# Turning the attention output of each pair of heads with transposing DMAs instead of TensorE transposes

### What does this kernel compute?

```python
xn = layernorm(x)
q, k, v = (einsum('ntc,hdc->nhtd', xn, w) for w in (w_q, w_k, w_v))
a = softmax(where(causal, -inf, einsum('nhtd,nhsd->nhts', q, k) / 8), axis=3)
y = einsum('nhts,nhsd->nthd', a, v).reshape(n, t, -1)        # 8 x 512 x 1024
s = einsum('btd,dm->btm', xn, Win) + bin_
h = relu(s[..., None] * W1 + b1)
g = einsum('btmh,mh->btm', h, W2) + b2
out = x + y @ w_o + (einsum('btm,md->btd', g, Wout) + bout)
```

### What was edited?

Job Y is taken out of the table of jobs (it stays for the last pair of the last batch). ScalarE rounds y32 in SBUF to y_hi, GpSimd subtracts to make y_lo, and SyncE issues two transposing DMAs for each pair, of 128 x 512 float16 each, into yT. Job O waits for these DMAs, the second y_norm of the same buffer waits for y_lo, and y_high waits for the DMAs of two pairs before.

```diff
--- before.py
+++ after.py
@@ -61,8 +61,6 @@
         found = []
         if place == 0 and not (last and slot + 4 >= PAIRS):
             found.append(("K", slot + 4))
-        if place == 3 and not (first and slot == 0):
-            found.append(("Y", slot - 1))
         if (slot, place) == (3, 2) and not last:
             found.append(("X", 0))
 
@@ -137,6 +135,16 @@
 
         done = listing(False, last)
         return base - len(done) + done.index(("O", 1))
+
+    def o_job(n, first, which):
+
+        return job_base(n, first) + listing(first, False).index(("O", which))
+
+    def yT_free(n, p):
+
+        if p < 6:
+            return o_job(n - 1, n == 1, p // 3) + 1
+        return o_job(n, False, -1) + 1
 
     def v_jobs_done(n, first, pair):
 
@@ -209,6 +217,8 @@
         p_lo = sb("p_lo", [P, 2, CH * 512], f16)
         rden = sb("rden", [P, 2, TT], f32)
         y32 = sb("y32", [P, 2, TT, P], f32)
+        y_hi = sb("y_hi", [P, 2, TT, P], f16)
+        y_lo = sb("y_lo", [P, 2, TT, P], f16)
         yT = sb("yT", [P, PAIRS, 2, T], f16)
         fs = sb("fs", [P, HALF], f32)
         ft = sb("ft", [P, HALF], f32)
@@ -255,6 +265,9 @@
         pv_done = sem("pv_done")
         rden_done = sem("rden_done")
         y32_done = sem("y32_done")
+        y_hi_done = sem("y_hi_done")
+        y_lo_done = sem("y_lo_done")
+        y_turned = [sem(f"y_turned{b}") for b in range(2)]
         ffn_step = sem("ffn_step")
         pool_on = sem("pool_on")
         sp_on = sem("sp_on")
@@ -330,6 +343,17 @@
                     sp.dma_start(stack[0:D, s, Q_MX:K_MX + 1, h, :], qk[r, b, QH:KL + 1, :]).then_inc(mx_in[s], 16)
 
 
+            def turn_y(n, p):
+                g = PAIRS * n + p
+                if positive(n):
+                    sp.wait_ge(job_done, yT_free(n, p))
+                    sp.sem_inc(sp_on, 1)
+                for a, (part, ready) in enumerate(((y_hi, y_hi_done), (y_lo, y_lo_done))):
+                    sp.wait_ge(ready, g + 1)
+                    sp.sem_inc(sp_on, 1)
+                    sp.dma_start_transpose(yT[:, p, a, :].rearrange("p (i t) -> p i t", t=P),
+                                           part[:, p % 2].rearrange("p i d -> p (i d)")).then_inc(y_turned[p % 2], 16)
+
             def maxima(g, p):
                 sp.wait_ge(mrow_done, g + 1)
                 sp.sem_inc(sp_on, 1)
@@ -360,6 +384,8 @@
                                 sp.wait_ge(job_read, k + 1)
                                 sp.sem_inc(sp_on, 1)
                                 sp.dma_start(out[before].rearrange("(i p) c -> p i c", p=P), res[:, :, :]).then_inc(out_in, 16)
+                        if c == 2 and not (first and slot == 0):
+                            turn_y(n if slot else n - 1, (slot - 1) % PAIRS)
 
             def epilogue():
                 for kind, which, k, _, _ in numbered_epilogue():
@@ -396,6 +422,13 @@
                 pool.wait_ge(p_hi_done, CH * g + c + 1)
                 pool.sem_inc(pool_on, 1)
                 pool.tensor_tensor(p_lo[:, p % 2, s], p32[:, p % 2, s], p_hi[:, p % 2, s], ALU.subtract).then_inc(p_lo_pool, 1)
+
+
+            def y_low(g, p):
+                b = p % 2
+                pool.wait_ge(y_hi_done, g + 1)
+                pool.sem_inc(pool_on, 1)
+                pool.tensor_tensor(y_lo[:, b], y32[:, b], y_hi[:, b], ALU.subtract).then_inc(y_lo_done, 1)
 
 
             def ffn(n, u):
@@ -426,6 +459,8 @@
                             p_low(PAIRS * n + slot, slot, CH - 1)
                         if c - 1 in LOW_POOL and not (last and slot + 1 >= PAIRS):
                             p_low(PAIRS * n + slot + 1, slot + 1, c - 1)
+                        if c == 1 and not (first and slot == 0):
+                            y_low(PAIRS * n + slot - 1, slot - 1)
                         for u in ffn_at(slot, c):
                             if u == 0 and not first:
                                 pool.wait_ge(job_done, at["O", -1] + 1)
@@ -485,6 +520,13 @@
                     act.wait_ge(pv_done, 2 * (g - 1))
                 nc.scalar.activation(p_hi[:, p % 2, c * 512:(c + 1) * 512], p32[:, p % 2, c * 512:(c + 1) * 512],
                                      ACT.Copy).then_inc(p_hi_done, 1)
+
+
+            def y_high(g, p):
+                act.wait_ge(y32_done, 2 * g + 2)
+                if positive(g - 1):
+                    act.wait_ge(y_turned[p % 2], 32 * (g // 2))
+                nc.scalar.activation(y_hi[:, p % 2], y32[:, p % 2], ACT.Copy).then_inc(y_hi_done, 1)
 
 
             def hidden(n, u, s_read):
@@ -533,6 +575,8 @@
                             exp(g, p, c)
                         for job in table[slot, c]:
                             high(n, *job)
+                        if c == 1 and not (first and slot == 0):
+                            y_high(g - 2, p)
                         for u in ffn_at(slot, c):
                             hidden(n, u, at["F", 0] + 1 if u == 0 else None)
                     if run:
@@ -656,6 +700,8 @@
             def y_norm(g, p, h):
                 src, b = y_bank[h][:, 0:TT * VW].rearrange("p (i d) -> p i d", d=VW), p % 2
                 dve.wait_ge(pv_done, 2 * g + h + 1)
+                if positive(g - 1):
+                    dve.wait_ge(y_lo_done, g - 1)
                 V.reciprocal(rden[:, h, :], src[:, :, D]).then_inc(rden_done, 1)
                 dve.wait_ge(rden_done, 2 * g + h + 1)
                 V.tensor_tensor(y32[:, b, :, h * D:(h + 1) * D], src[:, :, 0:D],
@@ -766,7 +812,13 @@
                         last = nc.tensor.transpose(dst[:, i * P:(i + 1) * P], y32[:, which % 2, i, :], id32[:, :])
                 elif kind == "O":
                     pairs = O_PAIRS[which]
-                    pe.wait_ge(job_read, y_read)
+                    g = PAIRS * (n - 1 if which < 0 else n) + pairs[-1]
+                    last_pair = g == PAIRS * NB - 1
+                    for p in range(g - 1, g + 1):
+                        if p == g and last_pair:
+                            pe.wait_ge(job_read, y_read)
+                        else:
+                            pe.wait_ge(y_turned[p % 2], 32 * (p // 2 + 1))
                     for p in pairs:
                         s = slice(p * C, (p + 1) * C)
                         last = three(dst[:, :], w_hi[:, 3, s], w_lo[:, 3, s], yT[:, p, 0, :], yT[:, p, 1, :],
@@ -882,7 +934,6 @@
                         for j in table[slot, c]:
                             job(n + 1 if j[0] == "X" else n, first, *j,
                                 x_read=at["X", 0] + 1 if j[:2] == ("Q", PAIRS) else None,
-                                y_read=at["Y", O_PAIRS[j[1]][-1] - PAIRS * (j[1] < 0)] + 1 if j[0] == "O" else None,
                                 o_read=at["O", -1] + 1 if j[0] == "R" else None)
                         if not (last and slot + 3 >= PAIRS):
                             approx(n, slot + 3, c)
```

### What did one profiled run look like?

How to read it: one execution, slowest core, us unless ns; L and a number is a source line. 1 busy time by engine, 2 the same in 40 slices (tenths; PEclk the granted TensorE clock), 3 DMA queues, 4 the chain that set the end, 5 groups by cost and what they waited for, 6 DMA issues and landing times.

```text
span 665.3 us, 21461 instructions
## 1 busy us (share of the span) xinstructions
PE 609.0 (92%) x7312; PEld 419.8 (63%) x7312; DVE 594.0 (89%) x1949; ACT 552.6 (83%) x1107; POOL 457.5 (69%) x521
## 2 busy tenths in 40 slices
PE   2468999999999999999999999999999999999784
PEld 1125676677757776677766776677767776677452
DVE  5787999999989999999999999999999999889732
ACT  3238898889989898889988899889988899789771
POOL 3005697758876697658876598658876598668871
PEclk9669999999999999999999999999999999999996
DMA  9442443244323443344334343343334343433100
GB/s 256 99 95 50 97 95 80 69 97 114 83 66 93 96 105 77 79 96 97 84 80 97 89 101 76 90 98 90 85 84 97 81 102 77 96 90 95 28 1 17
DMA packets 67597, 58.28 MB, mean 88 GB/s; under 512 B 8608, under 2 KB 67104, under 8 KB 67488
## 3 DMA queue, kind: packets, MB, share of 16 engines
q1 hardware_dynamic: 67488, 56.91, 35.7%
HBM read 4.32 MB, written 2.10 MB: 10 GB/s over the span
## 4 chain that ended last, share of the span: by engine, by line
DVE 46%; PE 39%; issue 7%; SPq 3%; POOL 2%; ACT 1%; DMA 0%; DVEq 0%; POOLq 0%; ACTq 0%
DVE approx L634 14%; PE job L731 13%; PE score L731 10%; PE y L731 8%; DVE qk L604 5%; DVE y L661 4%; PE approx L731 4%; DVE mx L634 4%; DVE v_lo L598 4%; DVE yT L607 4%; DVE p_lo L654 3%; DVE mx L641 3%; PE job L766 2%; SPq L294 1%; SPq L310 1%
## 5 line engine op out<-in xcount | busy, mean ns | idle before, releaser
L398 POOL TENSOR_TENSOR p_lo<-p,p_hi 128x512 f16<-128x512 f32 x256 | 308.1, 1208 | 141.9 <-ACT p_hi L486 141.9
L634 DVE CUSTOM_DVE_ANT_0 approx<-approx,maskb 128x512 f32<-128x512 f32 (+3 forms) x512 | 242.6, 506 | 24.3 <-PE approx L731 22.1
L479 ACT ACTIVATE p<-score 128x512 f32<-128x512 f32 x320 | 194.1, 607 | 55.3 <-PE score L731 50.7
L731 PE MATMUL score<-stack 128*128 128x512 f16 (+7 forms) x1024 | 223.2, 302 | 0.5 <-ACT p L479 0.4
L486 ACT ACTIVATE p_hi<-p 128x512 f16<-128x512 f32 x320 | 205.9, 644 | 1.7
L731 PE MATMUL y<-v_hi,p_hi 128*128 128x65 f16 x1280 | 149.8, 195 | 6.2 <-POOL p_lo L398 4.2
L731 PE MATMUL y<-v_lo,p_hi 128*128 128x64 f16 x1280 | 150.0, 194 | 0.0
L731 PE MATMUL y<-v_hi,p_lo 128*128 128x65 f16 x1280 | 149.9, 193 | 0.0
L731 PEld LDWEIGHTS y<-v_hi,p_hi 128*128 128x128 f16 x1280 | 120.1, 98 | 25.7 <-POOL p_lo L398 6.0
L731 PE MATMUL approx<-stack 128*128 128x512 f16 (+3 forms) x512 | 123.2, 303 | 9.6 <-DMA stack<-qk 6.2
L731 PEld LDWEIGHTS y<-v_lo,p_hi 128*128 128x128 f16 x1280 | 118.7, 98 | 8.0
(11 more groups left out here) (78 smaller groups left out, 968.5 us busy)
## 6 DMA issues: line engine op xcount, KB each, us to landing
stack<-qk SPq DMA_DIRECT2D x384, 128.0 KB, 2.4
xs<-x_dram SPq DMA_DIRECT2D x8, 256.0 KB, 5.7
out_dram<-res SPq DMA_DIRECT2D x8, 256.0 KB, 2.6
stack<-mrow SPq DMA_DIRECT2D x64, 2.0 KB
w_raw<-wqT_dram SPq DMA_DIRECT2D x1, 512.0 KB, 3.8
w_raw<-wkT_dram SPq DMA_DIRECT2D x1, 512.0 KB, 6.3
w_raw<-wvT_dram SPq DMA_DIRECT2D x1, 512.0 KB, 7.1
w_raw<-wo_dram SPq DMA_DIRECT2D x1, 512.0 KB, 8.5
```

The source lines that it names most:

```text
L398: pool.tensor_tensor(p_lo[:, p % 2, s], p32[:, p % 2, s], p_hi[:, p % 2, s], ALU.subtract).then_inc(p_lo_pool, 1)
L479: nc.scalar.activation(p32[:, p % 2, c * 512:(c + 1) * 512], score_bank[(CH * p + c) % 2][:, :], ACT.Exp, scale=SCALE).then_inc(exp_done, 1)
L634: last = V.tensor_tensor_reduce(src[:, at:at + w], src[:, at:at + w], maskb[:, T - w:T], 1.0, LOWEST, ALU.add, ALU.max, mx[:, b, h * TT + ...
L731: return nc.tensor.matmul(o, l, r, start=start, stop=stop)
```

### How long did it take before?

| | |
|---|---|
| median of 3 runs | 665.25 us (664.42 to 668.27) |
| the profiled execution | 667.12 us, span 665.3 us |
| TensorE (PE) busy | 609.0 us, 92% |
| VectorE (DVE) busy | 594.0 us, 89% |
| ScalarE (ACT) busy | 552.6 us, 83% |
| GpSimd (POOL) busy | 457.5 us, 69% |
| packets of DMA queue q1, share of 16 engines | 35.7% |
| chain that ended last | DVE 46%, PE 39%, issue 7% |

### What was expected?

TensorE and VectorE, taking turns, were taken to set the pace; 0.65 us less work per pair, counted as 0.4 us for 63 pairs, gave 665 - 25 = 640 us. It predicted 641 us, range 622 to 705 us.

### Did it help?

New time over old: 1.0126, so slower.

The changed kernel takes 674.64 us (median of 4 runs, 672.32 to 675.21), the one before 666.0 us. The ratio is 1.0126, with a 95% interval of 1.0108 to 1.0144: slower by 1.3%, 8.6 us.

The account below looks back on a forecast made before the run.

Parts of the forecast that it names:

- The gain: In each pair, TensorE and VectorE lose about 0.65 us of work; 0.4 us counted for 63 pairs, 25 us in all.
- stands close behind: In each pair, ScalarE's work comes to 8.2 us, near that of TensorE and VectorE, so less gain is counted.
- The step that failed first: In each pair, GpSimd gains one 1.2 us subtraction and comes to about 7.7 us of the pair's 8.9.
- The second step that failed: At job O: if a transpose costs like a copy, job O comes about a slot after its last transpose is issued.
- The rival that was named: Transposes holding SyncE or DMA engines 3 us or more delay q, k and maxima copies: about 750 us; slower 0.35.

### Why was the prediction wrong?

The forecast was a gain of 25 us, 641 us in all, with a chance of 0.57 for faster. The changed kernel took 674.6 us, 8.6 us more than the one before. A batch is eight slots, one for each pair of heads; job O is the output projection, which reads the turned result yT; p_lo and y_lo are low parts that GpSimd makes by subtraction.

**Main cause.** The change takes work off TensorE and VectorE, and the gain from that is real, but two new dependences cost more. With both taken away (the output projection reads an older pair, and y_lo is not made) the kernel took 647.8 us against 665.9 for the one before, a gain of 18.1 us. With y_lo put back on GpSimd alone it took 661.8 us, 14.0 us more; with the wait for the last pair's transposes put back as well it took the measured 674.6 us, 12.9 us more. These prices hold in this order; what y_lo costs with the wait in place was not measured.

**The gain** was forecast as 0.4 us for each of 63 pairs, since ScalarE "stands close behind". The step was right in kind and mis-sized: with both costs away a batch takes 73.1 us instead of 75.3, 2.2 us less where 0.4 us for each slot makes 3.2. The gain is 0.3 to 0.5 us in five slots and nothing in slots 2 to 4 together, which took 27.11 us before and 27.11 us then. In those three slots ScalarE was busy for 26.99 us before and for all 27.11 us then. On the mean it had a little room (64.1 of 70 us); there it had none.

**The step that failed first** is the sentence on GpSimd, that it "gains one subtraction of the size of p_lo, 1.2 us, and comes to about 7.7 us" of the 8.9 us of a pair. The sum allowed for it only in taking 0.4 us of gain instead of 0.65. The subtraction did take 1.25 us. But these are means, and from a stretch of short slots: a batch takes 75.3 us, 9.4 us a pair and not 8.9, and GpSimd had 7.0 us of work in it. Above all, no slot is the mean one: the FFN puts three units into slots 2 and 3, two into slots 1 and 4 to 7 and none into slot 0. With y_lo, GpSimd's records fill 9.36 of 10.19 us in slot 3 and 9.66 of 10.13 in slot 4, where before it had 8.44 of 8.99 and 8.35 of 9.46 us. Over slots 2 to 4 its 24.0 us and three times 1.25 us make 27.7 us, an estimate, where the slots had 27.1 us. There TensorE waits 3.0 us for p_lo in two slots. Over the whole run it waits 29.3 us for p_lo, against 4.2 before; leaving out y_lo brings this from 31.0 to 17.4 us (both with the older pair), so about half of the rise has another cause, which stays open. The slack that GpSimd has in slots 0 and 1 is of no use to it, since p_lo can't be made ahead of the scores. The rows of before had shown 51.5 of 70 us, a share that hid this.

**The second step that failed** is "job O comes about a slot after its last transpose is issued". A transpose does cost about as a copy does, as was assumed: it lands in 2.4 us, and holds SyncE for 1.2 us against 0.6. But the prediction did not ask when it is issued. SyncE works through its list in order, and the seven issues for the stacked operands come first. In one batch y_lo was ready at 364.4 us, the issue of its transpose began at 368.3, and TensorE was ready for job O at 369.3, one us after the issue and not a slot; it stood until 370.9. In the six steady batches it waited 0.5 to 1.6 us, and slot 1 was 8.83 us plus that wait in each of them, 9.94 us on the mean; with the older pair it was 8.67 us. Those 1.3 us for each batch make 7.6 of the 12.9 us, and slot 1 of the last batch 1.7 more. That the order of SyncE's list makes the transpose late is read from the trace; no run with another order was made.

**The rival that was named**, a transpose that holds SyncE or the DMA engines for 3 us or more and so delays the copies, did not come about. Two transposes for each pair raised the share of the DMA queue from 35.7% to 48.6% and took 2.4 us of SyncE's time, and with the transposes left out and the wait away, a batch took 74.85 us against 74.83 with them. So the chance of 0.35 for slower stood on a way that wasn't the one, and it is luck that the measured time lies within the range of 622 to 705 us, whose upper end that rival had set. The loss came from waiting for the two new producers, not from their use of the DMA engines.

**What was tried to get the gain** shows how tight the neighbours are. Moving the output projection of the last pair two places later gave back 3.0 us of 12.9: the wait for the transpose went, but the FFN's first unit then waited for this job, 0.8 us, and slot 1 stayed at 9.84 us. Making y_lo on VectorE in that kernel was 10.6 us slower than on GpSimd, 682.2 us. How a version would do that evens out GpSimd's slots, or issues the transposes ahead of the copies, was not tried.

### What carries over to other kernels?

When work moves to an engine with a share of free time, read its busy time in each slot of the period and not the mean: GpSimd was 74% busy before, but 8.4 of 9.0 us in one slot of eight, and its work no longer fitted into the slots around it. Do the same for the engine that stands close behind the full ones: ScalarE was 92% busy on the mean and full in three slots of eight, and there the change gained nothing. When a result moves from an engine to a DMA, ask three things in turn: when its source is ready, when the issuing engine's list comes to it, and when it lands. Here the issue came 2.9 to 3.9 us after the source was ready and the data 2.4 us after the issue, which cost 1.3 us in each steady batch.

### What did the runs show of the hardware?

- A transposing DMA of 128x512 float16 from SBUF to SBUF lands in 2.4 to 2.5 us, as a plain copy of 128 KB does (2.4 to 2.5 us), but holds SyncE for 1.20 to 1.24 us at most times instead of 0.60 to 0.65. Single issues of either kind took longer, the transposes up to 2.7 us and the plain ones up to 2.2. The transposes make many small packets: those under 512 B rose from 8,608 to 77,152. This cost no measurable time here.
- A VectorE subtraction of 128x512 with both inputs in SBUF took 0.69 us with GpSimd idle beside it and 1.10 us when it lay wholly within a subtraction of GpSimd, both in the kernel before. Its mean rose from 789 to 1119 ns when GpSimd ran one more subtraction for each pair. That instruction, on tiles that nothing else used, made the kernel 24.6 us slower.
